# Two stacked cross-attention blocks on eight cores: mask conversion, first key split and four loads moved in their queues

**Profile.** The page is one execution under the profiler, slowest core; times in us unless marked ns, Lnnn a source line. Parts: engine busy times, 40 slices in busy tenths (PEclk is TensorE's granted clock), DMA queues, the critical chain, the costliest instruction groups (busy, mean ns, idle before and its releaser), DMA issues.

```text
span 152.9 us, 3298 instructions; the slowest of 8 cores (148.1 to 152.9 us)
## 1 busy us (share of the span) xinstructions
PE 143.2 (94%) x1088; PEld 129.4 (85%) x1088; DVE 104.6 (68%) x328; ACT 101.3 (66%) x275; POOL 73.0 (48%) x78
## 2 busy tenths in 40 slices
PE   7788599999999999999979999999999999999992
PEld 7665368877778999999969989999999999979992
DVE  2448355876857569878298893757998998853471
ACT  3534655799778669879776767565979667636550
POOL 3404654389536009847595990001977966300000
PEclk9999758999999999999999999999999999999999
DMA  5889999999999237999894794003939322000000
GB/s 91 199 233 277 147 227 197 220 160 329 302 135 289 112 88 228 122 287 106 279 330 154 169 317 174 32 4 83 396 66 239 117 69 69 4 0 0 4 0 34
DMA packets 9265, 24.04 MB, mean 157 GB/s; under 512 B 1168, under 2 KB 2064, under 8 KB 8992
## 3 DMA queue, kind: packets, MB, share of 16 engines
q1 hardware_dynamic: 9248, 23.82, 61.0%
HBM read 23.67 MB, written 0.15 MB: 156 GB/s over the span
## 4 chain that ended last, share of the span: by engine, by line
PE 52%; DMA 22%; DVE 6%; ACT 5%; issue 5%; SPq 4%; POOL 3%; ACTq 0%; DVEq 0%
DMA wv_raw<-wv 11%; PE ring L434 6%; DMA wo_raw<-wo 6%; PE a_ps L586 6%; PE ring L268 6%; PE ring L270 6%; PE ring L269 6%; PE pt_ps L495 4%; ACT pr L719 4%; DVE pr L868 3%; DMA beta_rows<-beta_s 3%; DMA bv_s<-bv_rows 2%; PE ring L668 2%; PE o_ps L268 2%; PE o_ps L270 2%
## 5 line engine op out<-in xcount | busy, mean ns | idle before, releaser
L1086 POOL TENSOR_TENSOR woL<-wo_raw,woH 128x512 fp32r<-128x512 f32 x15 | 19.3, 1283 | 28.4 <-DVE woH L908 28.4
L1078 POOL TENSOR_TENSOR wvL<-wv_raw,wvH 128x512 fp32r<-128x512 f32 x15 | 19.9, 1335 | 13.3 <-ACT wvH L710 13.3
L1078 POOL TENSOR_TENSOR wkL<-wk_raw,wkH 128x512 fp32r<-128x512 f32 x16 | 20.7, 1308 | 7.2 <-ACT wkH L710 7.1
L868 DVE TENSOR_SCALAR_CACHE_REDUCE pr<-pr,rs 128x256 f32<-128x256 f32 x48 | 21.1, 477 | 0.8
L268 PE MATMUL ring<-ctxH,wkH 128*128 128x256 f32 x64 | 19.0, 297 | 0.0
L719 ACT ACTIVATE pr<-sc,nb 128x257 f32<-128x257 f32 x32 | 14.9, 476 | 4.4 <-DVE nb L861 4.2
L495 PE MATMUL pt_ps<-ident,pr 128*128 128x128 f32 x96 | 15.7, 288 | 2.3 <-DVE pr L868 2.1
L270 PE MATMUL ring<-ctxH,wkL 128*128 128x256 f32 x64 | 17.8, 279 | 0.0
L269 PE MATMUL ring<-ctxL,wkH 128*128 128x256 f32 x64 | 17.8, 279 | 0.0
L727 ACT ACTIVATE pt<-pt_ps 128x512 f32<-128x512 f32 x24 | 14.2, 592 | 5.0 <-PE pt_ps L495 4.9
L434 PE MATMUL ring<-hT,wq_raw 128*128 128x128 f32 x128 | 16.9, 275 | 0.0
(11 more groups left out here) (123 smaller groups left out, 375.7 us busy)
## 6 DMA issues: line engine op xcount, KB each, us to landing
wv_raw<-wv SPq DMA_DIRECT2D x8, 512.0 KB, 8.0
wk_raw<-wk SPq DMA_DIRECT2D x8, 512.0 KB, 8.2
wq_raw<-wq SPq DMA_DIRECT2D x8, 512.0 KB, 6.9
wo_raw<-wo SPq DMA_DIRECT2D x16, 256.0 KB, 5.3
beta<-beta_rows SPq DMA_DIRECT2D x8, 256.0 KB, 8.1
w_s<-w SPq DMA_DIRECT2D x2, 1024.0 KB, 9.7
w0o_s<-w0o SPq DMA_DIRECT2D x1, 512.0 KB, 12.6
rows_b<-out_rows SPq DMA_DIRECT2D x1, 384.0 KB, 14.0
```

The costliest lines, as they stand in the source:

```text
L868: t = dve.tensor_scalar(pr[:, s % 2, h, 0:SEQ], pr[:, s % 2, h, 0:SEQ], rs[:, s % 2, h:h + 1], None, ALU.mult, ALU.add, accum_out=told[:, ...
L1078: pool.tensor_tensor(half(flat(lo[:, n % WSLOTS]), h), half(raw[:, n % 2, :], h), as_f32(half(flat(hi[:, n % WSLOTS]), h)), ALU.subtract). ...
L1086: pool.tensor_tensor(half(flat(woL[:, n % 2]), h), half(wo_raw[:, :], h), as_f32(half(flat(woH[:, n % 2]), h)), ALU.subtract).then_inc(wo_ ...
```

**Starting point.**

| quantity | value |
|---|---|
| median of 3 runs | 154.99 us (154.59 to 156.05) |
| profiled execution, its own time | 154.69 us |
| its span, slowest core (core 5) | 152.9 us |
| spans of the 8 cores | 148.1 to 152.9 us |
| mean granted TensorE clock of the cores | 0.977 to 1.000 |
| busy: TensorE (PE), VectorE (DVE), ScalarE (ACT), GpSimd (POOL) | 143.2, 104.6, 101.3, 73.0 us |
| chain that ended last, by engine | PE 52%, DMA 22%, DVE 6%, ACT 5%, issue 5%, SPq 4% |

**Task.**

```python
# gated block; x is (4, 256, 256), the context kv is (4, 256, 256)
a = layer_norm(kv); Q = x @ Wq.T; K = a @ Wk.T; V = a @ Wv.T          # 16 heads of 16
s = where(mask, Q @ K^T * 0.25, -inf)
x = x + tanh(gate) * (softmax(s) @ V) @ Wo.T
for l in (1, 2):                                                      # 16 heads of 128
    h = layer_norm(x)
    q, k, v = h @ wq + bq, kv @ wk + bk, kv @ wv + bv
    k, v = concat(k, bias_k), concat(v, bias_v)
    x = x + (softmax(q @ k^T / sqrt(128)) @ v) @ wo + bo
h = layer_norm(x)
return x + gelu(h @ w_fc1 + b_fc1) @ w_fc2 + b_fc2
```

**Change tried.** The mask's conversion on VectorE moves ahead of the masking of the queries, and its load five places forward. The first half of the first key split (ScalarE's and GpSimd's) moves one step later, behind the first exponentials. The query rows `x` and the output bias rows `rows_b` leave their place behind the gated output weights and go into the sorted list at steps -7.5 and -4.5; VectorE's wait for `rows_b` moves to its last use. The MLP weights `w2` and `w1` go from steps 5 and 7 to 7.5 and 9. The context rows come in one transfer where there were two.

```diff
-ACT_HI = {-12: [(V, 0, 0), (V, 0, 1)], -11: [(K, 0, 0)], -10: [(K, 0, 1)], -9: [(V, 1, 0)], -8: [(V, 1, 1)],
+ACT_HI = {-12: [(V, 0, 0), (V, 0, 1)], -10: [(K, 0, 0), (K, 0, 1)], -9: [(V, 1, 0)], -8: [(V, 1, 1)],
...
-POOL_LO = {-12: [(V, 0, 1)], -11: [(K, 0, 0)], -10: [(K, 0, 1)], -9: [(V, 1, 0)],
+POOL_LO = {-12: [(V, 0, 1)], -10: [(K, 0, 0), (K, 0, 1)], -9: [(V, 1, 0)],
...
+            def load_x():
+                sp.dma_start(x[:, :], x_rows).then_inc(d_x, 16)
+
+            def load_rows():
+                sp.dma_start(flat(rows_b[:, :, :]), bass.AP(tensor=out_rows.tensor, offset=out_rows.offset,
+                                                            ap=[[0, P], [1, (LAYERS + 1) * HID]])).then_inc(d_rows, 16)
+
...
-            for t in range(TT):
-                sp.dma_start(c_rows[:, t, :], ctx_rows[:, t * HID:(t + 1) * HID]).then_inc(d_crows[t], 16)
+            sp.dma_start(flat(c_rows[:, :, :]), ctx_rows).then_inc(d_crows, 16)
             sp.dma_start(ident[:, :], ident_in).then_inc(d_ident, 16)
             sp.dma_start(flat(bv_s[:, :, :]), bv_rows).then_inc(d_bv, 16)
             sp.dma_start(prm[:, :], cols).then_inc(d_prm, 16)
+            sp.dma_start(mask8[:, :], mask_rows).then_inc(d_mask, 16)
             sp.dma_start(flat(xt_raw[:, :, :]), x_t).then_inc(d_xt, 16)
             sp.dma_start(flat(w0q_s[:, :, :]), w0q).then_inc(d_w0q, 16)
             sp.dma_start(flat(w0k_s[:, :, :]), w0k).then_inc(d_w0k, 16)
-            sp.dma_start(mask8[:, :], mask_rows).then_inc(d_mask, 16)
...
             sp.dma_start(flat(w0o_s[:, :, :]), w0o).then_inc(d_w0o, 16)
-            sp.dma_start(x[:, :], x_rows).then_inc(d_x, 16)
-            sp.dma_start(flat(rows_b[:, :, :]), bass.AP(tensor=out_rows.tensor, offset=out_rows.offset,
-                                                        ap=[[0, P], [1, (LAYERS + 1) * HID]])).then_inc(d_rows, 16)
...
-            later += [(5, load_w2), (7, load_w1)]
+            later += [(7.5, load_w2), (9, load_w1), (-7.5, load_x), (-4.5, load_rows)]
...
-            dve.wait_ge(q0_mm, 1)
-            mask_queries()
-            gated_keys_lo(0)
-
             dve.wait_ge(d_mask, 16)
             dve.tensor_copy(maskb[:, :], mask8[:, :]).then_inc(mask_s, 1)
...
             dve.wait_ge(mask_ready, 1)
+
+            dve.wait_ge(q0_mm, 1)
+            mask_queries()
+            gated_keys_lo(0)
...
-            dve.wait_ge(d_rows, 16)
             dve.wait_ge(gate_t, 1)
...
+            dve.wait_ge(d_rows, 16)
             dve.tensor_tensor(xb[:, :], o_ps[:, 0:HID], rows_b[:, LAYERS, :], ALU.add).then_inc(xb_add, 1)
```

More of the change, by code:

```diff
@@ L213, in build_program @@
         res = sb("res", [P, HID])
-        d_crows = [sem(f"d_crows{t}") for t in range(TT)]
+        d_crows = sem("d_crows")
         d_xt, d_w0q, d_prm, d_ident, d_w0k, d_w0v, d_w0o = [
@@ L843, in norm @@
                     if i == 0:
-                        dve.wait_ge(d_crows[t], 16)
+                        dve.wait_ge(d_crows, 16)
                     dve.bn_stats(ln_st[:, t, :], src).then_inc(ln_stat, 1)
```

**Predicted.** TensorE, busy in nine tenths of nearly every slice from about 17 us, bounds the kernel; 1.5 us gained in the gated block (up to 3 with the clock), nothing from the MLP loads: 153.3 us, between 151.2 and 155.1.

**Outcome.** The changed kernel is slower: 157.88 us against 155.06 us in the same series (medians of 20 runs each). The slowest core of the profiled execution is now core 1, with a span of 155.9 us.

The account below looks back on a forecast made before the run.

Parts of the forecast that it names:

- the sentence that gave the MLP loads nothing: Later MLP loads: they go where the DMA engines are idle or half busy, and were given nothing in the forecast.
- The rival: Second layer: second MLP weights land after VectorE wants them; stall 2 to 3 us, about 156.3 us; chance of slower 0.08.
- The gain in the gated block: Gated block's first steps, where TensorE still waits or loads set the pace: 1.5 us in all, up to 3.
- The forecast that the exponentials would gain 2.4 us, but TensorE only 0.7 to 1.4: Gated block: first exponentials from 17.09 to near 14.7; the value product keeps its place, so TensorE gains 0.7 to 1.4 us.
- The third value quad: Load in the gated block's chain, 16.18 us to land: up to 3 us earlier, so the gain isn't swallowed.
- the 512 KB taken out of the way: Bytes no longer ahead of the third value quad: at 157 GB/s, it would land up to 3 us earlier.

**Why the prediction was wrong.**

The prediction forecast 153.3 us, about 1.5 us of gain from the gated block and nothing from moving the MLP loads (154.99 less 1.5 is 153.5; the 0.2 us change nothing). The measured ratio is 1.0172, a loss of some 2.7 us on 155.06.

**The main cause is the new place of the first MLP weights, 1 MB, in SyncE's one list of loads.** Before, they were issued at 104.38 us on the slowest core, into a queue that had been nearly idle (DMA share 0.10 from 95 to 102 us) and held only a quad of query weights. In the changed kernel's slowest core they fell into a burst: bias rows at 109.40 us, query weights at 109.88, the 1 MB at 110.34, and half a quad of output weights, 256 KB, at 112.80. That half landed 10.25 us after its issue (median of the cores) where it had taken 6.2. VectorE copies it to a high part ahead of the softmax's scaling, so VectorE stood 2.1 to 4.6 us on every core where it had stood 0 to 0.8, and TensorE's transposes stood behind it. The second layer took 47.46 us where it had taken 44.44. With only the MLP loads moved the kernel took 1.0302 of the time before; with the first MLP weights put behind all output weights, and all else of the change kept, 0.9906; with them one place later, just behind that half quad, 1.0017; with only the second MLP weights put back it stayed at 1.0219.

**The step that failed is the sentence that gave the MLP loads nothing, because they went where the DMA engines were idle or half busy.** The page's digits there are means over 3.8 us: the slice before into which the megabyte went, 110.8 to 114.7 us, has a 3, but the slices on either side have a 9. In slices of 0.4 us from 109 us on, the changed kernel's slowest core shows how full the queue was around the urgent load (busy tenths of the DMA engines, then GB/s):

```profile
DMA  7930049999579999962589998999789962110000
GB/s 292 389 123 15 0 36 184 179 179 61 56 108 82 113 72 108 77 31 26 215 307 440 420 399 369 410 451 410 328 333 451 338 246 102 46 51 10 0 0 0
```

From 117.4 to 121.8 us the engines move some 395 GB/s almost without a pause; 1 MB at that rate is 2.7 us, an estimate. The landings show more: on the 8 cores the megabyte landed 2.8 to 4.5 us behind the query weights issued just ahead of it (median 3.85), and the half quad 0.6 to 1.3 us behind the megabyte, about what it took behind the query weights before (0.6 to 1.5). These 3.85 us, of the 4.05 that the half quad landed later, were the price of a megabyte in front of a load with no spare time, and the wait grew by 3.65 us in the median. What should have been asked is what is issued next behind each moved load, when it is needed and how long it took so far. Before, the half quad landed just in time: on six of the cores VectorE didn't wait for it, on the other two 0.6 and 0.8 us.

**The rival named the wrong one of the two loads.** The prediction's way to a slower kernel was that the second MLP weights would land after VectorE wants them. No core of the changed kernel waits for them at all, and with them at their new place and the first ones out of the way the kernel took 0.9906 of the time before, not to be told apart from the 0.9927 with both put back. The size named for that rival, 156.3 us, was nearer to what happened than the forecast, but by luck: the mechanism was another load's delay.

**The gain in the gated block was right in sign and about right in size.** The median of the cores reaches the residual sum behind the gated block at 43.72 us where it was 45.05, 1.3 us earlier, and with both MLP loads put back the kernel takes 0.9927 of the time before, 1.1 us, where 1.5 were forecast. Its parts are seen in the trace: the first exponentials start at 14.21 instead of 16.62 us, the first transposes at 17.89 instead of 19.04. The forecast that the exponentials would gain 2.4 us, but TensorE only 0.7 to 1.4, held in this execution; in four further kernels, which keep the early moves and only place the MLP loads otherwise, the exponentials gained 1.0 to 1.7 us and the transposes 0.8 to 1.1. The third value quad was to land up to 3 us earlier: it landed at 26.9 us where it had at 29.7 (medians of the cores). In all five of these kernels the residual sum behind the gated block came 0.9 to 1.3 us earlier, but the one behind layer 1 only 0.0 to 0.6 us earlier in four of them and 1.4 in the changed kernel, so how much of the gain reaches the large layers isn't settled by single executions. How the 1.1 us divide among mask, key split and the 512 KB taken out of the way was not tried alone.

**The fall of the clock adds to the loss on the slowest cores.** On the slowest core TensorE idled 2.44 us, its mean granted clock was then 0.76 and 0.81 in two stretches of 4 us, so part of that time ran at the lower of its two levels, and the query products that took 1.05 us before took 1.91. In the second layer the mean granted clock was 0.97 on three cores, the three slowest of the kernel, and 1.00 on the other five. Two cores with nearly the same wait and idle time show what that cost. VectorE waited 4.15 us on core 1 and 4.07 on core 3, and TensorE's idle time ahead of the transposes was 2.44 and 2.45 us. On core 1, whose clock fell, TensorE was busy for 46.2 us in the layer, which took 49.7; on core 3, whose clock stayed at 1.00, it was busy for 44.5, and the layer took 48.0. So about 1.7 us of the 5.3 by which the slowest core's layer exceeded the median before go with the clock, and most of the rest with the wait. Why the clock fell on one of the two and not on the other, no run shows.

**What to carry to other kernels.**

A load that nobody needs for 30 us is not free when all loads go through one list: its price is the time that its bytes take in the busy queue (3.85 us for 1 MB here), paid by whatever is issued next behind it. Before a bulk load is moved, look up the next small loads behind its new place, their time from issue to landing and the slack of the one who waits; put the bulk load behind the last urgent one, as the kernel that had the first MLP weights last of all did (0.9906 where the change as made had 1.0172). And judge where a queue is free by sub-microsecond slices and by who waits, not by a busy share averaged over several microseconds.

**What the runs showed of the hardware.**

One thing had not been expected. From 111.8 to 115.8 us the DMA engines of the changed kernel's slowest core were nine tenths busy in most slices of 0.4 us and yet moved about 100 GB/s; from 117.4 us they moved 395. Two loads were then at the head of the queue: half a quad of output weights (issued at 109.02, landed 5.6 us later, at 114.6) and behind it the bias rows (issued at 109.40, landed 7.9 us later, at 117.3), which are one row of 2 KB read into all 128 partitions, 256 KB in all. From 114.6 us on the bias rows stood there alone, and the engines, still nine tenths busy until 115.8, moved 72 to 108 GB/s. A busy share alone therefore doesn't say how much a queue moves. That the bias rows are the reason follows only from the times at which they were issued and landed; it wasn't tried by itself.
